# State-space stage with its output summed onto the residual in token layout on TensorE

## What was changed

Mean and variance for the state-space layer's normalization are computed by VectorE in the feed-forward stage for chunks 0 to 13 (14 and 15 in iterations 0 and 1 of the state-space stage) and kept for all chunks (`smv`); ScalarE and VectorE turn them into scale and bias in two batches. The four scans of a chunk become one, over a decay row whose first column of each sequence is zero. For the output, TensorE now makes, for each tile of 92 tokens, one PSUM sum in token layout of `h` (times the identity, plain float32, 256 columns), the skip term (per 128 features three matmuls of 128 columns) and the state term (three matmuls of 256 columns); ScalarE copies it over `h`. The skip and state matmuls with 276 columns, the copy to `oT`, the transposes back and VectorE's addition leave the stage. On ScalarE the copy out now stands before the copy of the next chunk's transposes (`ln_hi`). Some set-up tiles move in SBUF, and the tail is ordered anew.

```diff
-            def skip_term(c, u):
-                pe.wait_ge(s["res_sb"], 2 * NCH + c)
-                for m in range(KD):
-                    mm3(banks(O, T)[:, m, :], dhi[:, m, :], dlo[:, m, :], xhi[u][:, m, :], xlo[u][:, m, :], True, False)
-            def state_term(c, u):
+            def state_out(c, u):
                 pe.wait_ge(s["s_lo"], c + 1)
-                for m in range(KD):
-                    ms = slice(m * P, (m + 1) * P)
-                    i = mm3(banks(O, T)[:, m, :], chi[:, ms], clo[:, ms], shi[u][:], slo[u][:], False, True)
+                pe.wait_ge(s["res_added"], 2 * NCH + c)
+                for t in range(TPC):
+                    ts = slice(t * TT, (t + 1) * TT)
+                    o = tok3(O)[:, t, :]
+                    nc.tensor.matmul(o, idt[0:TT, 0:TT], tiles(h, c)[:, t, :], start=True, stop=False)
+                    for k in range(KD):
+                        mm3(o[:, k * P:(k + 1) * P], xhi[u][:, k, ts], xlo[u][:, k, ts], dhi[:, k, :], dlo[:, k, :], False, False)
+                    i = mm3(o, shi[u][:, ts], slo[u][:, ts], chi[:], clo[:], False, True)
                 i.then_inc(s["so_ps"], 1)
...
             def ssm(c, u, half):          # TensorE
                 n = c + 2 * NCH
                 if live(c, -1):
-                    pe.wait_ge(s["res_added"], 2 * NCH if fixed(c) and c < 2 else 2 * NCH + c - 2)
+                    pe.wait_ge(s["lo_done"], n + 1)
+                    if c < 2:
+                        pe.wait_ge(s["res_added"], 2 * NCH)
                     ln_transpose(pe, n + 1)
...
                 if live(c, 1):
-                    state_term(c - 1, 1 - u)
-                if live(c, 2):
-                    if not live(c, -1):
-                        pe.wait_ge(s["res_added"], 2 * NCH + c - 2)
-                    back_transpose(pe, 2 * NCH + c - 2, n + 1 if live(c, -1) else 3 * NCH - 1)
+                    state_out(c - 1, 1 - u)
...
-                if live(c, 0):
-                    skip_term(c, u)
...
+            def take_out(c):
+                act.wait_ge(s["so_ps"], c + 1)
+                nc.scalar.activation(tiles(h, c), tok3(O), ACT.Copy).then_inc(s["res_added"], 1)
+
             def ssm(c, u, half):          # ScalarE
                 n = c + 2 * NCH
-                if live(c, -1):
-                    ln_hi(act, n + 1, 1 - u)
                 if live(c, 3):
                     rows_rstd(c - 3)
...
                 nc.scalar.activation(shi[u][:], hs[u][:], ACT.Copy).then_inc(s["s_hi"], 1)
                 if live(c, 1):
-                    result(2 * NCH + c - 1, s["so_ps"], c, None)
-                if live(c, -2):
-                    ln_rstd_act(act, n + 2)
+                    take_out(c - 1)
+                if live(c, -1):
+                    ln_hi(act, n + 1, 1 - u)
...
                 if live(c, 3):
                     norm_rows(c - 3)
                 if live(c, -2):
-                    ln_norm_act(act, n + 2, c + 2)
+                    state_norm_act(act, n + 2, c + 2)
...
             def ffn(c, u, first, last):   # VectorE
...
                 split(5)
+                if not (fixed(c) and c < 2):
+                    state_stats(c - 2)
                 ln_norm(dve, n + 2, ahead(c + 2))
+                if not (fixed(c) and c < 2):
+                    state_moments(c - 2)
                 split(6)
+                if not (fixed(c) and c < 2):
+                    state_keep(c - 2)
                 split(7)
...
             def ssm(c, u, half):          # VectorE
-                if live(c, -2):
-                    ln_stats(dve, n + 2, c + 2)
...
-                    for b in range(SEQ):
-                        bs = slice(b * L, (b + 1) * L)
-                        i = nc.vector.tensor_tensor_scan(hs[u][:, bs], at[:], state_ps[:, bs], 0.0, ALU.mult, ALU.add)
-                    i.then_inc(s["s_scan"], 1)
+                nc.vector.tensor_tensor_scan(hs[u][:], at[:].rearrange("p b l -> p (b l)"), state_ps, 0.0, ALU.mult,
+                                             ALU.add).then_inc(s["s_scan"], 1)
...
-                if live(c, -2):
-                    ln_nb_dve(dve, n + 2)
-                if live(c, 2):
-                    add_back(dve, 2 * NCH + c - 2, c - 2)
```

More of the change, by code:

```diff
@@ L65 @@
 BIG = 65536.0
-ROWS_PAD = 10080
+ROWS_PAD = 10136
 EPS = 1e-5
@@ L125, in fusion_kernel @@
         clo = sbuf(pre, "clo", [P, D], F32R)
-        dmat = sbuf(pre, "dmat", [P, KD, P])
         dhi = sbuf(pre, "dhi", [P, KD, P], F32R)
         dlo = sbuf(pre, "dlo", [P, KD, P], F32R)
-        at = sbuf(pre, "at", [P, L])
+        at = sbuf(pre, "at", [P, SEQ, L])
+        smv = sbuf(pre, "smv", [TT, NTILE, 2])
+        srstd = sbuf(pre, "srstd", [TT, NTILE])
+        snb = sbuf(pre, "snb", [TT, NTILE])
+        sst = sbuf(pre, "sst", [TT, TPC, 6])
+        smt = sbuf(pre, "smt", [TT, TPC, 2])
         lat = sbuf(pre, "lat", [P, 1])
@@ L137, in fusion_kernel @@
         b2t = sbuf(pre, "b2t", [P, KD])
-        onesf = sbuf(pre, "onesf", [P, P])
         gsum = sbuf(pre, "gsum", [P, 2])
@@ L144, in fusion_kernel @@
         rev = sbuf(pre, "rev", [TT, E])
-        upf = sbuf(pre, "upf", [TT, TT])
         up = sbuf(pre, "up", [TT, TT], BF16)
@@ L150, in fusion_kernel @@
         layers = ExitStack()
+        dmat = sbuf(layers, "dmat", [P, KD, P])
+        onesf = sbuf(layers, "onesf", [P, P])
+        upf = sbuf(layers, "upf", [TT, TT])
         w1st = sbuf(layers, "w1st", [P, KD, F])
@@ L198, in fusion_kernel @@
         slo = [sbuf(pre, f"slo{u}", [P, T], F32R) for u in range(2)]
-        lv = sbuf(pre, "lv", [TT, TPC])
         rlv = sbuf(pre, "rlv", [TT, TPC])
@@ L274, in fusion_kernel @@
         res_sb res_tr res_added
-        h_out_a h_out_b rbn_done rmv_done lv_done rlv_done rrs_done rnb_done rows_done rxT_done rx_done
+        h_out_a h_out_b at_zero sbn_done sag_done sst_done sln_done srs_done snb_done rbn_done rmv_done rlv_done rrs_done rnb_done rows_done rxT_done rx_done
         lg_ps lg_taken tno_done rt rt_act rt_pe scattered0 scattered1 scattered2 xz_done
@@ L487, in ln_rstd @@
             nc.gpsimd.tensor_tensor(nb[:], mn[:], rstd[:], ALU.mult).then_inc(s["nb_done"], 1)
[L489 to L501, removed]
         def ln_norm_act(act, n, c):
@@ L509, in ln_norm_act, with state_norm_act @@
                                          scale=rstd[:, t:t + 1], bias=nb[:, t:t + 1])
+            i.then_inc(s["xn_done"], 1)
+        def state_norm_act(act, n, c):
+            act.wait_ge(s["snb_done"], 1 if c < NCH - 2 else 2)
+            act.wait_ge(s["xT_done"], n)
+            for t in range(TPC):
+                k = slice(c * TPC + t, c * TPC + t + 1)
+                i = nc.scalar.activation(xt[:, t, :], tiles(h, c)[:, t, :], ACT.Identity, scale=srstd[:, k], bias=snb[:, k])
             i.then_inc(s["xn_done"], 1)
@@ L740, in _ @@
             chunks(pe, ffn, NCH)
-            def skip_term(c, u):
-                pe.wait_ge(s["res_sb"], 2 * NCH + c)
-                for m in range(KD):
-                    mm3(banks(O, T)[:, m, :], dhi[:, m, :], dlo[:, m, :], xhi[u][:, m, :], xlo[u][:, m, :], True, False)
-            def state_term(c, u):
-                pe.wait_ge(s["s_lo"], c + 1)
-                for m in range(KD):
-                    ms = slice(m * P, (m + 1) * P)
-                    i = mm3(banks(O, T)[:, m, :], chi[:, ms], clo[:, ms], shi[u][:], slo[u][:], False, True)
+            def state_out(c, u):
+                pe.wait_ge(s["s_lo"], c + 1)
+                pe.wait_ge(s["res_added"], 2 * NCH + c)
+                for t in range(TPC):
+                    ts = slice(t * TT, (t + 1) * TT)
[4 more added lines that the diff above has]
+                    i = mm3(o, shi[u][:, ts], slo[u][:, ts], chi[:], clo[:], False, True)
                 i.then_inc(s["so_ps"], 1)
@@ L792, in ssm @@
                 if live(c, -1):
-                    pe.wait_ge(s["res_added"], 2 * NCH if fixed(c) and c < 2 else 2 * NCH + c - 2)
+                    pe.wait_ge(s["lo_done"], n + 1)
+                    if c < 2:
+                        pe.wait_ge(s["res_added"], 2 * NCH)
                     ln_transpose(pe, n + 1)
-                if live(c, 0):
[L797 to L803, removed]
-                if live(c, 1):
-                    state_term(c - 1, 1 - u)
-                if live(c, 2):
-                    if not live(c, -1):
-                        pe.wait_ge(s["res_added"], 2 * NCH + c - 2)
-                    back_transpose(pe, 2 * NCH + c - 2, n + 1 if live(c, -1) else 3 * NCH - 1)
+                pe.wait_ge(s["lo_done"], n + 1)
+                if c:
+                    pe.wait_ge(s["s_scan"], c)
+                for k in range(KD):
+                    i = mm3(state_ps, bhi[:, k, :], blo[:, k, :], xhi[u][:, k, :], xlo[u][:, k, :],
+                            k == 0, k == KD - 1)
+                i.then_inc(s["s_ps"], 1)
+                if live(c, 1):
+                    state_out(c - 1, 1 - u)
```

(87 more changed lines are left out.)

## The program it belongs to

```python
def _layernorm(x, axis=-1, eps=1e-05):
    m = jnp.mean(x, axis=axis, keepdims=True)
    v = jnp.var(x, axis=axis, keepdims=True)
    return (x - m) / jnp.sqrt(v + eps)
...
        A = jnp.exp(log_A)                                # one decay for each of 128 states
        x_proj = jnp.einsum('bld,nd->bln', x, B_w)        # x: the normalized h
        def step(h, u):
            h = A * h + u
            return (h, h)
        _, hs = jax.lax.scan(step, h0, jnp.swapaxes(x_proj, 0, 1))
        y = jnp.einsum('lbn,dn->bld', hs, C_w)
        y = y + x * D_param
```

## The kernel as it stood

| what | value |
| --- | --- |
| median of 3 runs | 1436.05 us (1435.91 to 1437.53) |
| the profiled execution's own time | 1429.67 us, its span 1427.9 us |
| busy over the span | TensorE 1351.1 us (95%), VectorE 800.1 us (56%), ScalarE 710.7 us (50%) |
| mean granted TensorE clock | 0.961 |
| feed-forward stretch, 340 to 370 us | TensorE busy 29.66 us of 30, VectorE 21.98, ScalarE 24.61, clock 1.00 |
| state-space waits, 404 to 556 us | ScalarE `shi` for VectorE `hs`: 33.0 us in 16 waits; ScalarE `xhi` for TensorE's transposes: 17.0 us in 11 |
| scan `hs` on VectorE | 64 instructions of 128x69, first at 404.7 us, last at 546.2 us, median 269 ns |

### Its profile

The page is one execution under the profiler, slowest core; times in us unless marked ns, Lnnn a source line. Parts: engine busy times, 40 slices in busy tenths (PEclk is TensorE's granted clock), DMA queues, the critical chain, the costliest instruction groups (busy, mean ns, idle before and its releaser), DMA issues.

```text
span 1427.9 us, 27780 instructions
## 1 busy us (share of the span) xinstructions
PE 1351.1 (95%) x9670; PEld 1321.8 (93%) x9670; DVE 800.1 (56%) x2047; ACT 710.7 (50%) x1579; POOL 429.2 (30%) x406
## 2 busy tenths in 40 slices
PE   8999998999958877899999999999999999999997
PEld 8999997999957877899999999999999999999997
DVE  5688886777757786735435435435435435435432
ACT  4555555888847555535434435434434434434432
POOL 1467764111100567761111211111211122111111
PEclk9999999999996577899999999999999999999999
DMA  8950003000001123342322212212112202210000
GB/s 287 254 113 0 0 0 119 1 0 0 1 9 33 52 68 98 113 107 56 102 56 55 91 41 76 76 27 80 53 34 88 68 17 81 64 22 7 11 10 10
DMA packets 89390, 84.89 MB, mean 59 GB/s; under 512 B 39876, under 2 KB 80256, under 8 KB 89072
## 3 DMA queue, kind: packets, MB, share of 16 engines
q1 hardware_dynamic: 44496, 70.08, 15.7%
q0 software_dynamic: 44544, 13.22, 6.4%
q10 hardware_dynamic: 288, 0.79, 0.2%
HBM read 56.84 MB, written 32.56 MB: 63 GB/s over the span
## 4 chain that ended last, share of the span: by engine, by line
PE 58%; DVE 1%; ACT 1%; issue 0%; POOLq 0%; DVEq 0%
PE S L560 7%; PE S L561 7%; PE S L562 7%; PE O L916 7%; PE O L918 7%; PE O L917 7%; PE R L560 6%; PE R L562 6%; PE R L561 6%; PE X L834 1%; DVE hm L1558 0%; DVE mlo L1552 0%; POOLq L91 0%; ACT L1165 0%; ACT gl L1165 0%
## 5 line engine op out<-in xcount | busy, mean ns | idle before, releaser
L1676 POOL DMA_INDIRECT out_h<-ys,tix x72 | 152.1, 2113 | 640.9 <-ACT ys L1155 400.6
L1558 DVE TENSOR_TENSOR hm<-gl,S 128x374 f32<-128x374 f32 (+1 forms) x144 | 78.2, 543 | 333.9 <-ACT gl L1165 333.9
L916 PE MATMUL O<-wohi,mhi 128*124 128x256 f32 (+3 forms) x792 | 226.1, 285 | 3.5 <-DVE wolo L1500 3.1
L917 PE MATMUL O<-wolo,mhi 128*124 128x256 f32 (+3 forms) x792 | 223.3, 282 | 0.0
L918 PE MATMUL O<-wohi,mlo 128*124 128x256 f32 (+3 forms) x792 | 223.3, 282 | 0.0
L560 PE MATMUL S<-gxhi,whi 128*128 128x374 f32 (+3 forms) x576 | 193.3, 336 | 3.8 <-DVE hm L1558 3.8
L562 PE MATMUL S<-gxhi,wlo 128*128 128x374 f32 (+3 forms) x576 | 193.2, 335 | 0.0
L561 PE MATMUL S<-gxlo,whi 128*128 128x374 f32 (+3 forms) x576 | 193.2, 335 | 0.0
L560 PE MATMUL R<-gxhi,whi 128*128 128x374 f32 (+1 forms) x480 | 160.4, 334 | 0.0
L561 PE MATMUL R<-gxlo,whi 128*128 128x374 f32 (+1 forms) x480 | 160.0, 333 | 0.0
L562 PE MATMUL R<-gxhi,wlo 128*128 128x374 f32 (+1 forms) x480 | 160.0, 333 | 0.0
(11 more groups left out here) (250 smaller groups left out, 3291.5 us busy)
## 6 DMA issues: line engine op xcount, KB each, us to landing
wst<-in_w SPq DMA_DIRECT2D x16, 1368.0 KB, 8.8
wost<-in_wo SPq DMA_DIRECT2D x8, 1280.0 KB
xrows<-wst SPq DMA_DIRECT2D x1, 9275.0 KB, 47.9
pst<-in_patches SPq DMA_DIRECT2D x7, 864.0 KB, 6.0
out_h<-h SPq DMA_DIRECT2D x16, 276.0 KB
gr<-xrows SPq DMA_DIRECT2D x16, 258.8 KB
gr<-xrows SPq DMA_DIRECT2D x24, 128.4 KB
gr<-xrows SPq DMA_DIRECT2D x8, 256.7 KB
```

What stands on the lines that cost most here:

```text
L916: nc.tensor.matmul(o, lh, wohi[0:hn, i, :], start=i == 0, stop=False)
L917: nc.tensor.matmul(o, lh, wolo[0:hn, i, :], start=False, stop=False)
L1558: nc.vector.tensor_tensor(hm[i % 2][0:hn, 0:n], gl[i % 2][0:hn, 0:n], banks((S, R)[i % 2], n, hn)[:, 1, :], ALU.mult).then_inc(s["hm_done" ...
L1676: pool.indirect_dma_start(out=out, out_offset=bass.IndirectOffsetOnAxis(tix[j][0:a, t:t + 1], 0), in_=ys[t][0:a, :], in_offset=None, bound ...
```

## On the chip

Slower: a run takes 2.5% more time than it did.

The changed kernel takes 1471.79 us (median of 4 runs, 1468.95 to 1474.98) against 1435.98 us: a ratio of 1.0253, 95% interval 1.0219 to 1.0286, or 35.8 us slower. The four executions of the changed kernel lie in two pairs, near 1469 and near 1475 us, and the trace is of the upper pair.

A forecast was written before the change was run, and what follows sets the result against it. No engine full; waits between TensorE, VectorE and ScalarE set the state-space pace. About 27 us lost there, 1 to 2 in feed-forward, about 8 returned; leaning expensive, it forecast plus 16 us: 1452 us, range 1422 to 1476.

The forecast's parts named there:

- The pace after: State-space stage, per chunk: output block, copy out, `xhi`, `rows`, then transposes and projection: 8.6 to 11.5 us, plus about 0.4 handovers.
- 27 for the iterations that route: State-space stage: some 2 us lost at the wide end over 12 to 13 iterations that also route, about 27 us.
- the ring: State-space stage: waits passed between TensorE, VectorE and ScalarE set the pace; about 27 us lost at the wide end.
- my 3.5 to 6.4: State-space stage: TensorE's new output block was forecast at 3.5 to 6.4 us per chunk.
- Eighteen float32r matmuls of 128 columns: New output block on TensorE: these cost between 1.1 us (276-column rate) and 4.0 us (plain rate) per chunk.
- the expensive end: Upper part of the state-space cost range, leaned to at a clock near full: plus 16 us for the kernel.
- the cheap end: New output block: the eighteen narrow matmuls run by columns at the 276-column rate, 1.1 us.
- The three plain-float32 matmuls with the identity: New output block on TensorE: three matmuls of 256 columns at 1.73 ns a column, 1.3 us.
- VectorE loses 0.94 us per chunk, three scan starts and the statistics: State-space stage: VectorE sheds the addition (0.94 us per chunk), three scan starts, and the statistics, which go to feed-forward.
- I charge only 1 to 2 us in all: Feed-forward stage: the moved statistics cost 1 to 2 us in all, as VectorE has 8 us free of 30.
- The early iterations and the shorter tail return about 8 us: Early state-space iterations and the shorter tail: together they give back about 8 us.
- the other side: State-space stage: narrow matmuls at the wide rate, high clock held; chunk about 8.5 us, kernel 1420 us; chance of faster 0.33.

## Review

### Why the prediction had the direction right and the size wrong

**The main cause.** The change slowed the kernel because the new output block is long and ScalarE's copy of it stands in ScalarE's program ahead of the two normalizations that TensorE needs next. ScalarE waited 50.6 us for the block in 14 chunks, after which TensorE waited 20.2 us for `rows` and 18.4 us for `xt`. The copy out stood ahead of both normalizations before the change too, but waited only 4.6 us in all; the longer block made the order dear. With nothing but this order turned (the copy out and the `xhi` copy behind the normalizations), the kernel took 1436.97 us instead of 1471.79: 34.8 us less. That this is nearly the whole loss of 35.8 us is chance. In the traces, which lie 37.2 us apart, 28.9 us came back in the state-space stage, 5.3 between that stage and the experts, and 3.0 in the feed-forward stage, whose code was the same; 8.5 us of loss in the feed-forward stage stayed. The Trainium skill, "PSUM — Partial Sum Buffer", section "Engine vs sequencer instructions", says that ScalarE's queue is strictly first in, first out; the trace agrees, with the normalizations starting behind the copy in every iteration that has both.

**"The pace after: output block, copy out, `xhi`, `rows`, transposes, projection: 8.6 to 11.5 us plus 0.4."** That waits passed round from TensorE's block over ScalarE back to TensorE set the pace was right, and 11.07 us per chunk lay in the range; the stage lost 24.6 us where I had 27 for the iterations that route. I did not see that ScalarE's order made the ring. But the terms were off and made up for each other. I left out the normalization `xt`, 1.48 us behind `rows` on the same engine. I put the transposes for the router and the input and the projection at 2 us at a clock near full; the mean granted clock was 0.80. Behind the wait for `xt` TensorE ran at the lower level (matmuls of 276 columns start 0.23 us apart there, against 0.13), and the input's transposes and the projection alone took 2.59 us in the round from 511.50 to 524.06 us. The output block was 4.5 to 5.6 us per chunk, in the middle of my 3.5 to 6.4, but by the clock and not by the rate of its narrow matmuls, as the next point shows.

**"Eighteen float32r matmuls of 128 columns cost 1.1 to 4.0 us; I lean to the expensive end."** They start 0.08 us apart at the high clock, about 1.5 us for the eighteen: the cheap end. A third of the block then takes 1.27 us (508.04 to 509.31), the block 3.8; what it took beyond that it took where its first matmuls ran at the lower level. The three plain-float32 matmuls with the identity were sized well, at 0.43 us each at the high clock against 0.44. The Trainium skill, "FP8 and Floating Point Precision", section "TensorE Precision Notes", says that true FP32 takes four passes through the array; an estimate from it, 4 x 256 columns at 2.4 GHz, is 0.43 us, and the trace agrees. TensorE's added work did not by itself set the pace: in the run where little waited for the output block any more (ScalarE 4.9 us; its skip matmuls reading other data of the same size, the copy of the transposes at the head of the iteration) all its matmuls fitted into 112.8 us of scans, against 166.1 in the changed kernel and 141.5 before.

**"VectorE loses 0.94 us per chunk, three scan starts and the statistics"**, to which I gave no price in the state-space stage, since no engine was full there. This was the largest wrong step. With the old output path put back and only the moved statistics and the single scan kept, the scans spread over 117.1 us instead of 141.5, although VectorE had been busy only 108 us of the 141.5. Those 24.4 us went with VectorE's work, with its 12.1 us of waits for ScalarE's `rstd`, and with a clock that rose from 0.72 to 0.85; the three were not separated. With the new output block the stage took 166.1 us, 49.0 us more; the 24.6 us lost against the kernel before are only the difference, and my sum, which came near it, had no term for the gain.

**"I charge only 1 to 2 us in all" for the statistics in the feed-forward stage.** They cost 11.2 us: 8.5 in the stage and 2.7 at the handover. I judged by VectorE's free 8 us of 30, an average; but the statistics stood just ahead of the normalization that TensorE's transposes wait for, and TensorE was full. With the same statistics moved behind the last subtraction of the iteration the stage was 8.5 us shorter, with VectorE just as loaded, though the kernel only 4.0 us (1467.76). With them back in the state-space stage altogether the kernel took 1462.96 us, 8.8 less. Why the handover grew was not looked into.

**"The early iterations and the shorter tail return about 8 us."** Neither did: from the first chunk's scan to the fourth's it took 25.5 us instead of 22.9, and the stretch from the last scan to the experts grew from 59.3 to 62.4 us. From the first chunks on ScalarE stood 3 to 4 us before each copy out, so the ring held there too.

Together: I forecast 16 us from 27 lost in the ring, 1 to 2 in the feed-forward stage and 8 returned, which add up to 20 to 21; nothing accounts for the other 4 to 5. The ring's part came near, partly by luck; the 11.2 us of the feed-forward stage and the 8 us that did not come back are what was missing. What I named for the other side, cheap narrow matmuls and a clock that holds, was half true: the matmuls were cheap, the clock 0.80, and the kernel slower all the same, because ScalarE's order kept TensorE waiting.

### What to carry to other kernels

When an engine's copy has to wait for a longer block of another engine, look at what stands behind it in its program: whatever the other engine needs next belongs ahead of that copy. Price the relief of an engine that is busy three quarters of a stage, too: in a ring of waits its work and its own waits can count although it is never full. And a small task moved into another engine's free time is free only at a place where nobody waits for what comes behind it.

### What the runs showed of the hardware that I had not expected

- Float32r matmuls of 128 moving columns (92 stationary) start 0.08 us apart at the high clock, those of 256 columns 0.12 and of 276 columns 0.13 us.
- One scan of 276 columns takes 729 ns, four of 69 columns that overlap took 0.85 us together: joining them saved 0.12 us per chunk. A subtraction of the same 276 columns takes 446 ns.
- With the same matmuls per chunk the mean granted clock of the state-space stage differed: it rose from 0.72 before to 0.85 with the old output path, the moved statistics and the single scan, and from 0.80 as changed to 0.86 with ScalarE's normalizations ahead of the copy. It was 0.93 where the copy of the transposes was early as well and TensorE hardly waited.
